# K and V projections contracted over 128 and twice 64 rows, first batch's statistics taken alone, and the first tile turned amid V's products

**Profile.** One profiled execution on the slowest core, in us unless ns is written; L12 is line 12 of the kernel. 1 busy time (PEld: TensorE's weight loads), 2 busy tenths in 40 slices (PEclk: granted clock), 3 DMA queues, 4 the chain that ended last, 5 costly groups with the idle time before them and its releaser, 6 DMA issues.

```text
span 852.5 us, 19950 instructions
## 1 busy us (share of the span) xinstructions
PE 816.3 (96%) x7374; PEld 708.5 (83%) x7374; DVE 525.1 (62%) x1506; ACT 519.2 (61%) x2088; POOL 255.0 (30%) x217
## 2 busy tenths in 40 slices
PE   8999999999999999999999999999889999998995
PEld 6799989998999899788887888878778778876774
DVE  2668876676676777844655357545886745545553
ACT  3687758867885887367664576546644466722332
POOL 1233314322341354012430133302343035753000
PEclk9999999999999999999999999999999999999999
DMA  9711100010001011200010000100001003220000
GB/s 257 256 43 38 37 16 25 25 38 13 31 31 37 2 38 38 63 2 4 31 45 26 2 14 32 45 14 1 20 27 46 12 12 133 67 70 20 8 7 12
DMA packets 31687, 34.93 MB, mean 41 GB/s; under 512 B 4144, under 2 KB 29808, under 8 KB 31600
## 3 DMA queue, kind: packets, MB, share of 16 engines
q1 hardware_dynamic: 29920, 30.80, 11.1%
q0 software_dynamic: 960, 2.62, 1.0%
q10 hardware_dynamic: 720, 0.39, 0.2%
HBM read 16.50 MB, written 13.11 MB: 35 GB/s over the span
## 4 chain that ended last, share of the span: by engine, by line
PE 75%; DVE 11%; ACT 6%; issue 3%; POOL 3%; DMA 2%; SPq 0%; POOLq 0%
PE psum L1294 14%; PE psum L686 13%; PE psum L650 11%; PE psum L1408 5%; PE psum L631 4%; PE psum L1429 3%; PE psum L1439 3%; PE psum L1328 3%; PE psum L582 2%; PE psum L1385 2%; ACT cross_probs L399 2%; PE psum L1684 2%; PE psum L598 2%; POOL window_E L852 1%; PE psum L666 1%
## 5 line engine op out<-in xcount | busy, mean ns | idle before, releaser
L399 ACT ACTIVATE cross_probs<-psum,cross_mx 128x77 f32<-128x77 f32 x512 | 160.7, 383 | 37.8 <-DVE cross_mx L481 37.7
L852 POOL TENSOR_TENSOR window_E<-window_E,window_wrc 128x768 f32<-128x768 f32 x64 | 93.3, 1472 | 234.3 <-DVE window_wrc L1207 226.8
L322 POOL TENSOR_TENSOR cross_probs<-cross_probs,cross_rc 128x1232 f32<-128x1232 f32 x32 | 72.1, 2252 | 205.6 <-DVE cross_rc L554 205.6
L399 ACT ACTIVATION_READ_ACCUMULATOR cross_probs<-psum,cross_mx 128x1 f32 x512 | 130.3, 265 | 0.0
L900 ACT ACTIVATE window_E<-psum,window_wmx 128x192 f32<-128x192 f32 x256 | 103.7, 435 | 29.7 <-DVE window_wmx L1156 29.5
L686 PE MATMUL psum<-cross_Uhi,cross_pThi 128*128 128x256 f32 x320 | 93.2, 291 | 2.9 <-DVE cross_pTlo L489 2.8
L686 PE MATMUL psum<-cross_Uhi,cross_pTlo 128*128 128x256 f32 x320 | 90.5, 283 | 0.0
L686 PE MATMUL psum<-cross_Ulo,cross_pThi 128*128 128x256 f32 x320 | 90.5, 283 | 0.0
L686 PEld LDWEIGHTS psum<-cross_Uhi,cross_pThi 128*128 128x128 f32 x320 | 61.1, 191 | 4.7 <-issue 2.9
L1156 DVE TENSOR_REDUCE window_wmx<-psum 128x4 f32<-128x768 f32 x64 | 58.2, 951 | 8.7 <-PE psum L1335 8.5
L1408 PE MATMUL psum<-window_WoT,window_OT 128*128 128x256 f32 x256 | 62.0, 385 | 1.0 <-ACT window_OT L941 1.0
(11 more groups left out here) (249 smaller groups left out, 1949.0 us busy)
## 6 DMA issues: line engine op xcount, KB each, us to landing
all_XR<-x SPq DMA_DIRECT2D x4, 1024.0 KB, 13.1
x_rows<-cross_x1b SPq DMA_DIRECT2D x32, 128.0 KB, 1.7
all_XR<-cross_x1b SPq DMA_DIRECT2D x32, 128.0 KB, 2.0
z_rows<-all_XR SPq DMA_DIRECT2D x32, 128.0 KB, 1.7
out<-window_outb SPq DMA_DIRECT2D x32, 128.0 KB, 1.7
window_Wst<-WqkvT SPq DMA_DIRECT2D x1, 1536.0 KB, 6.6
cross_WqT<-xWqT SPq DMA_DIRECT2D x1, 1024.0 KB, 13.9
cross_Wo<-xWo SPq DMA_DIRECT2D x1, 1024.0 KB, 16.2
```

The source lines that it names most:

```text
L322: pool.tensor_tensor(pr, pr, cols(rc[:, t % 2], M), ALU.mult).then_inc(probs_made, 1)
L399: ins = act.activation(probs[:, t % 4, at], banks_s[j][:, M * hd - c0:M * (hd + 1) - c0], ACT.Exp, bias=mx[:, t % 2, hd:hd + 1], accum_out ...
L852: pool.tensor_tensor(e, e, cols(rc[:, t % 2, 4 * g:4 * g + 4], 3 * W), ALU.mult).then_inc(probs_made, 1)
```

**Starting point.**

- Time, median of 3 runs: 855.4 us (855.32 to 859.61)
- Profiled execution, its own time: 854.26 us
- Profiled span: 852.5 us
- Mean granted TensorE clock: 0.999 of full speed
- TensorE matmul busy: 816.3 us (96%), 7374 instructions
- VectorE busy: 525.1 us (62%)
- ScalarE busy: 519.2 us (61%)
- GpSimd busy: 255.0 us (30%)
- TensorE on the chain of waits that ended last: 75%

**Computes.**

```python
def _L0_xattn_ref(x, context, Wq, Wk, Wv, Wo, bo):      # 16 heads of 64
    q = (x @ Wq).reshape(B, N, HEADS, DIM_HEAD).transpose(0, 2, 1, 3)
    k = (context @ Wk).reshape(B, M, HEADS, DIM_HEAD).transpose(0, 2, 1, 3)   # Wk: 192 x 1024
    v = (context @ Wv).reshape(B, M, HEADS, DIM_HEAD).transpose(0, 2, 1, 3)
    dots = jnp.einsum('bhnd,bhmd->bhnm', q, k) * SCALE
    attn = jax.nn.softmax(dots, axis=-1)
    out = jnp.einsum('bhnm,bhmd->bhnd', attn, v)
    out = out.transpose(0, 2, 1, 3).reshape(B, N, HEADS * DIM_HEAD)
    return out @ Wo + bo
...
    x = x + jnp.tanh(g_xattn[0]) * _L0_xattn_ref(_layernorm(x), ctx_768, ...)
    x = x + jnp.tanh(g_ffn[0]) * _L0_ffn_ref(_layernorm(x), ...)   # windowed + routed attention
    return x
```

**Modification.** The 192 context channels are contracted as 128 rows (tiles WA and ctxA) and 64 rows. The 64-row part of two neighbouring pairs of heads lies in the two halves of the array's rows (WB; ctxB holds the 64 channels twice). The first batch's standard deviations are computed alone, before G's low parts; the second batch's statistics move into the loop. The first tile is turned after V's first two products, and ScalarE takes its high part after two of V's evacuations. Three small allocations change their place, and GpSimd has one more wait in the last batch.

```diff
@@ tiles
-        Wkv = s.sb("Wkv", [XKC, 2, 2, XI])
+        WA, WB = s.sb("WA", [P, 2, XI]), s.sb("WB", [P, 2, XP // 2, P])
-        ctx = s.sb("ctx", [XKC, 2, B * M])
+        ctxA, ctxB = s.sb("ctxA", [P, B * M]), s.sb("ctxB", [P, B * M])
+        MEASURED = (TB, TB + 3, TB + 6, 2 * TB, 2 * TB + 4, 2 * TB + 7, 2 * TB + 10, 2 * TB + 13, NT)
@@ loads
-            return ps[(0, 1, 2, 6, 3, 4, 5, 7)[p]]
+            return ps[(0, 1, 2, 3, 4, 5, 7, 3)[p]]
+        def load_low(eng, v, name, sem):
+            for j in range(2):
+                eng.dma_start(WB[XR2 * j:XR2 * (j + 1), v],
+                              d[name][P:XC].rearrange("k (i j n) -> j k i n", j=2, n=P)[j]).then_inc(sem, 16)
-            sp.dma_start(ctx[:], d["ctxT"].rearrange("(k p) n -> p k n", p=XKC)).then_inc(k_loaded, 16)
-            sp.dma_start(Wkv[:, 0], d["xWk"].rearrange("(k p) n -> p k n", p=XKC)).then_inc(k_loaded, 16)
+            sp.dma_start(ctxA[:], d["ctxT"][0:P]).then_inc(k_loaded, 16)
+            sp.dma_start(WA[:, 0], d["xWk"][0:P]).then_inc(k_loaded, 16)
+            for j in range(2):
+                sp.dma_start(ctxB[XR2 * j:XR2 * (j + 1)], d["ctxT"][P:XC]).then_inc(k_loaded, 16)
             load_x(0, x_first)
             sp.dma_start(WqT[:], d["xWqT"].rearrange("(k p) n -> p k n", p=P)).then_inc(wq_loaded, 16)
-            sp.dma_start(Wkv[:, 1], d["xWv"].rearrange("(k p) n -> p k n", p=XKC)).then_inc(v_loaded, 16)
+            sp.dma_start(WA[:, 1], d["xWv"][0:P]).then_inc(v_loaded, 16)
+            load_low(sp, 1, "xWv", v_loaded)
@@ GpSimd, last batch
+                        if t == 1:
+                            pool.wait_ge(u_mult, UN * B)
@@ ScalarE
+            load_low(act, 0, "xWk", k_loaded)
             for p in range(XP):
+                if p == 2:
+                    high_h(0, 0)
                 act.wait_ge(kv_mult, XP + p + 1)
                 act.activation(flat(vT[:, p]), v_bank(p)[:, 0:B * M], ACT.Copy).then_inc(kv_evac, 1)
-            high_h(0, 0)
@@ VectorE
-            def deviations(m):
+            def deviations(m, first, end):
...
             for i in range(TB):
                 measure(i)
+            deviations(0, 0, TB)
+            normalise(0, 0)
             for n in range(GN):
                 low_g(-1, n)
-            dve.wait_ge(x_second, 16)
-            for i in range(TB, 2 * TB):
-                measure(i)
-            deviations(0)
-            normalise(0, 0)
             normalise(1, 1)
             low_h(0, 0)
@@ VectorE, first batch's row
                             if u == 0:
+                                dve.wait_ge(x_second, 16)
+                            if u == 3:
                                 dve.wait_ge(x_rest, 16 * (B - 2))
-                            measure(2 * TB + 2 * u)
-                            measure(2 * TB + 2 * u + 1)
+                            for n in range(MEASURED[u], MEASURED[u + 1]):
+                                measure(n)
+                            if u == 2:
+                                deviations(1, TB, 2 * TB)
                             if u == TB - 1:
-                                deviations(1)
+                                deviations(2, 2 * TB, NT)
@@ TensorE
-            def project(v, p, bank):
-                for kc in range(2):
-                    ins = pe.matmul(bank[:, 0:B * M], Wkv[:, v, kc, P * p:P * (p + 1)], ctx[:, kc], start=(kc == 0), stop=(kc == 1))
-                ins.then_inc(kv_mult, 1)
+            def project(v, i, banks):
+                for j in range(2):
+                    p = 2 * i + j
+                    pe.matmul(banks[j][:, 0:B * M], WA[:, v, P * p:P * (p + 1)], ctxA[:], start=True, stop=False, skip_group_check=True)
+                for j in range(2):
+                    rows = slice(XR2 * j, XR2 * (j + 1))
+                    ins = pe.matmul(banks[j][:, 0:B * M], WB[rows, v, i], ctxB[rows], start=False, stop=True, skip_group_check=True)
+                    ins.then_inc(kv_mult, 1)
-            pe.wait_ge(k_loaded, 16 * 2)
-            for p in range(XP):
-                project(0, p, ps[p])
+            pe.wait_ge(k_loaded, 16 * 6)
+            for i in range(XP // 2):
+                project(0, i, ps[2 * i:2 * i + 2])
...
-            pe.wait_ge(v_loaded, 16)
-            for p in range(XP):
-                pe.wait_ge(g_lo, p + 1)
-                project(1, p, v_bank(p))
+            pe.wait_ge(v_loaded, 16 * 3)
             pe.wait_ge(pool_once, 4)
-            pe.wait_ge(kv_evac, 2 * XP)
-            turn(0, 0)
+            for i in range(XP // 2):
+                pe.wait_ge(g_lo, (2, 5, 7, GN)[i])
+                if i == 1:
+                    turn(0, 0)
+                if i == 3:
+                    pe.wait_ge(kv_evac, XP + 4)
+                project(1, i, (v_bank(2 * i), v_bank(2 * i + 1)))
             pe.wait_ge(wo_loaded, 16)
```

More of the change, by code:

```diff
@@ L26 @@
 XP = XH // 2
-XKC = XC // 2
+XR2 = XC - P
 S1 = XH * M
@@ L428, in measure @@
                 dve.bn_aggr(MV[:, i], bst[:, 2 + i % 2]).then_inc(ahead_mv, 1)
-            def deviations(m):
[L432 to L435, removed]
+            def deviations(m, first, end):
+                dve.wait_ge(ahead_mv, end)
+                n, la, lb = (RSQRT_STEPS + 1) * m, LA[:, 0:end - first], LB[:, 0:end - first]
+                dve.tensor_scalar(la, MV[:, first:end, 1], EPS, None, ALU.add).then_inc(rstd_step, 1)
                 dve.wait_ge(rstd_step, n + 1)
-                rsqrt_newton(dve, RS[:, at], LA[:], LB[:], rstd_step, n + 1)
+                rsqrt_newton(dve, RS[:, first:end], la, lb, rstd_step, n + 1)
             def low_u(b, n):
@@ L726, in windowed_attention @@
         WoT = s.sb("WoT", [P, HP, C])
+        k["gam"], k["nk"], k["NK"], k["NV"] = s.sb("gam", [P, CC]), s.sb("nk", [P, HP]), s.sb("NK", [P, HP * H]), s.sb("NV", [H, IN])
         OT = s.sb("OT", [P, HP * P])
@@ L761, in windowed_attention @@
         pT, pTe = s.sb("wpT", [P, H, P]), s.sb("wpTe", [P, HP, P])
-        k["gam"], k["nk"], k["NK"], k["NV"] = s.sb("gam", [P, CC]), s.sb("nk", [P, HP]), s.sb("NK", [P, HP * H]), s.sb("NV", [H, IN])
         bank_v, bank_o = ps[6], ps[7]
```

**Forecast.** TensorE was taken to set the pace of the first 32 us once weights are there; 3.3 us saved, less 0.3 for loads and 0.5 given back, makes 2.5, so 852.9 us from 855.4, range 850.8 to 855.3.

**Outcome.** New time over old: 0.9965, so close to no change.

| | before | changed |
|---|---|---|
| Time, median of 20 runs each | 858.24 us (853.93 to 863.77) | 854.69 us (851.01 to 859.11) |
| Ratio changed / before | | 0.9965, 95% interval 0.995 to 0.9979 |
| Profiled execution, span | 852.5 us | 856.1 us |
| Mean granted TensorE clock in it | 0.999 | 0.988 |

A forecast was written before the change was run, and what follows sets the result against it.

The forecast's parts named there:

- the start of the first scores: End of the opening projections: first scores at 28.8 us instead of 32.1, saving 3.3 us.
- V's start: Opening, after G's low parts: V may start near 21 us, hardly earlier than 21.63 before, losing part of K's gain.
- VectorE's chain: Before V: x tile about 12.6 us, eight statistics 4.7, root about 2.1, normalising 0.4; G's low parts begin near 19.9.
- What the split saves: Projections K and V: 16 full-height and 16 64-row instructions, the latter 3.2 us; each shrinks 1.1 us, at most 1.8.
- The tail between V and the scores: Between V's end, near 28.6 us with the turn inside it, and the first scores: the 2 us there go.
- Loads: Ahead of K: more and smaller loads may take 0.3 us of the gain.
- What is given back: First batch: eight moved statistics and a second root make the tile with the root overrun its 8 us; 0.5 us lost.
- the strongest way to a slower kernel: First batch: all 6.8 us of moved VectorE work delay the maxima and so TensorE, giving 859.2 us.

**Why the prediction was right.**

The forecast was a gain of 2.5 us, from 855.4 to 852.9 us: 3.3 us at the beginning, less 0.3 for loads, less 0.5 given back in the first batch. Measured were 3.0 us (ratio 0.9965, 0.995 to 0.9979), and 2.5 to 3.4 us between runs of equal clock. The gain was forecast well, the time less so: 855.4 was the median of three runs, 20 runs gave 858.24, and so the changed kernel's 854.69 lies 1.8 us above the forecast, though inside its range (850.8 to 855.3).

**The main cause** is the start of the first scores: 28.84 us after the change against 32.11 before, 3.27 us earlier. Two things make it. With the new order alone (statistics of one batch first, turn inside V, the old products) the first scores began at 30.05, 2.06 us earlier, of which 0.3 are the earlier landing of K's weights in that execution; with the new products and loads alone at 30.60, 1.5 us earlier. 1.8 and 1.5 make up the 3.3 us. That they add up so well is partly chance, since each has its own wait for VectorE: 0.35 us ahead of V with both, 0.98 us ahead of the turn with the products alone.

**V's start.** The forecast said that V would start near 21, held back by VectorE's chain from the x tile on, and not gain what K gains. V started at 20.82, released by two of G's low parts. K ended 1.5 us earlier than before (15.7 against 17.2), and 0.8 of that reached V. About half of what is missing is VectorE's hold: TensorE, done with G, stood 0.35 us for the low parts. The other half the forecast did not have: ahead of G TensorE waited 0.92 us for ScalarE to evacuate K instead of 0.61, as K's last two banks now become ready together. The chain itself was right in sum by two errors: x landed 0.3 us later than it was put (12.9), and the eight statistics took 4.35 us and not 4.7.

**What the split saves: wrong in size.** The forecast took a quarter off the 64-row products and the old pace for the 128-row ones, and so 1.1 us less in each projection. It was 0.7: K took 7.9 us against 8.57, and V as much with the products alone (7.8 against 8.51). Both parts were off, in opposite directions. The two halves work at once: four 64-row instructions took 0.72 us, and 1.23 with both products in the same half. But each change between full height and 64 rows adds about 0.19 us, twice in every eight instructions and so up to eight times in a projection, 1.5 us in all. The time came out by luck: V with the turn took 8.0 us instead of the 7.6 that the forecast implied, but it started 0.2 us before the 21 that was assumed, and the 0.2 us that the forecast left between V's end and the scores was not there.

**The tail between V and the scores.** The forecast took the 2 us of evacuation, turn, and high and low part out of the chain. That held: in the changed kernel the scores follow the last product of V at once (28.84 us), where they came 2 us after it before (30.13 to 32.11).

**Loads: right in size, wrong in place.** Split loads were charged 0.3 us at K. K in fact began 0.8 us earlier in the two traces compared (7.86 against 8.66); over all traces it began at 7.78 to 8.34 us in five with the split loads and at 8.19 to 8.66 in three with the old ones, so a part of that is scatter. The x tile landed later, at 12.9 to 13.5 us in the five against 12.2 to 12.6 in the three, and as VectorE's chain sets V's start, that is where the loads are paid: 0.3 us in the two compared.

**What is given back: right in size, wrong in place.** The forecast put 0.5 us on the tile with the additional root. That tile took 0.15 us longer: the lead of the scores fell there from 3.34 us (70.09 against 73.43) to 3.19. The 0.5 us fell at the first batch's end, where TensorE waits for VectorE and the change left three statistics instead of two: 20.63 us instead of 20.10 from the last tile to the next scores with the new order and the old products, and 20.11 again in the changed kernel with one measurement moved away. The other 6 us of VectorE's moved work cost nothing that can be seen, so the strongest way to a slower kernel (all 6.8 us on TensorE's path) was off.

**The clock,** which the forecast did not consider. In the changed kernel's profiled execution it cost 1.2 us more at the first batch's end (21.81 against 20.63 us), where the clock stood at half after a pause of 2.15 us, and some 5 us at the very end (1.4 us ahead of the kernel before at 837 us, 3.6 behind it when the spans ended, with the clock at 0.50 from 838 us on). Other executions had it elsewhere or nowhere. It is not the cause of the difference, since the gain stands at each of seven mean clocks. The third measurement may cost more than its 0.5 us by it: five executions with three statistics at the batch's end (the changed kernel and three variants, one of them twice) had a pause of 2.1 us there, and in four the clock fell behind it; in three with two statistics and a pause of 1.6 us it did not. The times don't bear it out, with a mean clock of 0.994 over 20 runs against 0.993 over 26 of the kernel before, so what that adds to the time stays open.

**What to carry to other kernels.**

Before pricing a shorter product, ask which engine releases the next stage: here a projection that ended 1.5 us earlier was worth 0.8, because 0.3 went to ScalarE's evacuation behind it and 0.35 to VectorE's statistics, which could not start before a load's landing. Work that is moved off a critical beginning is free only where the engine has slack. Look for it where the chain of waits goes through that engine (the batch's end, 0.5 us) and not where it is busiest (the tile with the root, 0.15 us). Packing short contractions into both halves of the array took the 64-row products to about half of their time here, but each change of height had its price; sorting the products by height should save most of it, which no run here tried. And where the clock scatters, compare runs of equal mean clock: the new order alone looked worth nothing over all runs and was worth 1.2 to 1.7 us at equal clock.

**What the runs showed of the hardware.**

- 64-row products in the two halves overlapped: a group of four instructions with 308 columns took 0.72 us, and 1.23 with both products in one half. Less 0.19 for the change of height that is 0.53 against 1.04, a full overlap; the split into these terms is worked out. The Trainium skill, TensorEngine Tiling (Array Packing), Key Properties, says that tiles load weights and multiply independently; the trace agrees.
- Each change between full height and 64 rows cost about 0.19 us, read from groups that differ only in what came before them (1.04 against 1.23 us; a turn 0.22 against 0.37). 96 rows after 128 showed no such cost (24 instructions in 6.22 us after the turn, 0.259 each), 96 rows after G's 64 did (eight in 2.27 us, 0.2 more). A kernel with the products sorted by height was not run.
- 64, 96 and 128 rows cost the same at 308 columns: 0.26 us an instruction without a change of height, and a group of four took 1.23 us at 128 rows as at 64 in one half with it.
- TensorE's clock fell to half (1.2 GHz) behind pauses of 1.0 to 2.15 us, in some executions and not in others: in the changed kernel after 2.15 us at the batch's end, but not in the kernel with the new order and the old products after 2.1 us at the same place; with these products alternating between two accumulations right after 2.1 us ahead of K; with the new products in the old order after 1.0 us ahead of the first scores. The changed kernel thus took 851.0 us at a mean clock of 0.999 and 859.1 at 0.986.
